# Order of the gated values: rounding copies between the gate's Silu calls, the last group's residual term moved back, output products begun at tile 2

## The chip, the cores and the metric

The kernel runs on one core of one Trainium2 chip. The metric is the device time of one launch in microseconds (us). Three runs of the kernel before gave 1465.18, 1459.09 and 1467.58 us, a median of 1465.18. One more execution was recorded by the profiler; it took 1461.18 us, of which 1457.8 us are the profile's span.

## The reference

The program is one layer of a Perceiver-like network on x (16 batches, 64 tokens, 512 columns). Three blocks follow one another, each with a layer norm ahead and a residual sum behind it: cross-attention to 1601 context rows, a recurrent mixer, and a two-of-32 prototype layer. The change lies in the end of the mixer, which is this part of the reference:

```python
y = jnp.moveaxis(ys, 0, 1).reshape(Bsz, Tlen, DI)
y = (y + skip * value) * jax.nn.silu(gate)
return jnp.einsum('bti,oi->bto', y, W_out)
```

`gate` is the product of the normed x with the first 1024 rows of `W_in`, `value` the silu of a short convolution, and `ys` what the recurrence gives.

## The kernel before, in words

The mixer works on two halves of the batches (`hf` 0 and 1), 512 columns (time by batch) each. The 1024 inner rows are eight tiles of 128, the index `v` or, for the recurrence's output, the group `g`, both 0 to 7. All large products are taken in three passes of f16 parts: a value is written as a high half (a rounded f16 copy, made by ScalarE, scale 16) and a low half (what the rounding lost, made by VectorE).

Every engine has its own instruction list in a fixed order, written out by hand; semaphores tie the lists together. There is no planner. In each half, behind the loop over the eight groups, comes the stage that the change touches. Its steps are:

- TensorE, lines 894 to 910: eight gate products (`wide`, line 905, whose matmuls are on line 696), v = 0 to 7, 12 matmuls each, into PSUM bank `v % 6`. After v = 5 it does `kernels(NG-1)` (line 836, 128 small matmuls on banks 6 and 7). Gate product 6 waits for Silu 0 and product 7 for Silu 1, as they write their banks again. After v = 7 it waits for Silu 5 (`s_gs`, 6) and does `outputs(NG-1)` (line 857, 64 small matmuls into bank 5), the last group's recurrence output.
- ScalarE, lines 1253 to 1260: eight Silu calls from the banks to `gate`, then eight Copy calls from `gtmp` to `vh`, the high halves (`s_ghi`). Each Copy waits for its gated value (`s_gy`).
- VectorE, lines 1739 to 1751: for each v the gated value `gtmp = val * gate` (line 1746; two buffers, `v % 2`), and right behind it the low half of v - 1 (`split_gated`, line 1637, which waits for the high half of v - 1 and counts up `s_glo`). A gated value from v = 2 on waits for both halves of v - 2 (the semaphores stand at v - 1). Ahead of v = 2 stands `outputs(NG-1)` (line 1669): it adds `skip * value` to the bank that TensorE's `outputs` filled, writes it to `val[:, 7]` and counts up `s_yv`.
- TensorE, lines 912 to 933: the output product, in two quarters of the inner rows, `q` = 0 (v 0 to 3) and `q` = 1 (v 4 to 7). Each has four token tiles t of 12 matmuls into bank t (line 930). It waits for both halves of the four values (`s_ghi`, `s_glo`), and `q` = 0 also for all eight Silu calls, since banks 0 and 1 hold gate products 6 and 7. In half 1, between t = 1 and t = 2 of `q` = 1, it waits for `s_yv` and does the transposes of the next layer norm (line 502) for the first four token tiles.
- VectorE then adds the output to x (line 1756) as each t of `q` = 1 is done; in half 0 it first does the second part of the recurrence's last chunk (`chunk`, lines 1592 and 1595, 16 instructions), in half 1 the layer norm's moments and first two normed tiles (lines 1297 to 1313).

SyncE loads the f16 weights, one chunk for four gate products or for one quarter; a chunk's load is issued when the products of the chunk two before it are done (line 405). GpSimd waits for gate product 7 of half 0 and then loads the normed x of half 1. Half 1 begins on TensorE with the value products (line 696) right behind the output product of half 0.

Of the kernel before, what the change touches and what calls it, by code (L numbers as in the profile page):

```python
# [25 lines left out]
ACT = mybir.ActivationFunctionType  # L26
# [12 lines left out]
VC = DI // P  # L39
NG = 8  # L40
# [10 lines left out]
XS, WS = 16.0, 256.0  # L51
# [24 lines left out]
def wait(eng, sem, n):  # L76

    if isinstance(n, int) and n <= 0:
        return
    eng.wait_ge(sem, n)  # L80


def build(nc, x_in, ctx_in, w_in, wkv_in, wp_in, proto_in, protot_in, bias_in, conv_in, dwb_in, skip_in, alog_in,
          dtb_in, temp_in, out):
    es = ExitStack()
    with es:
# [3 lines left out]
        def sem(name):  # L90
            return es.enter_context(nc.semaphore(name))
# [35 lines left out]
        def carve(n, dt=F32):  # L127
            a = cursor[0]
            cursor[0] += n
            assert cursor[0] <= words, cursor  # L130
            v = arena[:, a:a + n]
            return v if dt == F32 else v.bitcast(dt)
# [28 lines left out]
        vh = carve(VC * HT // 2, F16).rearrange("p (v t) -> p v t", v=VC)  # L161
# [28 lines left out]
        gtmp = bt  # L190
# [74 lines left out]
        s_bt, s_k, s_kk, s_yp, s_yv = sem("b_ready"), sem("kernel_products"), sem("kernel_masked"), sem("y_products"), sem("y_ready")  # L265
        s_ct = sem("c_ready")
        s_kh, s_ye = sem("kernels_of_two_heads"), sem("y_of_even_batches")
        s_gp, s_gs, s_gy, s_ghi, s_glo = sem("gate_products"), sem("gate_silu"), sem("gated"), sem("gated_hi"), sem("gated_lo")
# [21 lines left out]
        def later_spread(hf, g):  # L290

            u = SUB * hf + 2 + g // 2
            return u if g % 2 == 1 and u < 2 * SUB else None
# [25 lines left out]
        def chunk_at(half, n):  # L319

            return 2 + half * HCHUNKS + n
# [22 lines left out]
        def weights_there(pe, s):  # L344
            if s < 2:
                pe.wait_ge(s_wlo, 2)
            else:
                pe.wait_ge(s_w16[s % 2], 32 * (s // 2))
# [139 lines left out]
        def _(pe):  # L488
            mm = nc.tensor.matmul

            def bank(b):
                return ps[:, b, :]

            def layer_norm(k):
                var, stdd, xnr, tr, hi, lo = ln_sems[k]
                xn, banks = LN[k]
                for i in range(4):
                    pe.wait_ge(xnr, i + 1)
                    wait(pe, hi, i - 1)
                    wait(pe, lo, i - 1)  # L500
                    for c in range(DC):
                        last = nc.tensor.transpose(bank(banks[i % 2])[:, c * P:(c + 1) * P],
                                                   xn[:, i % 2, c * P:(c + 1) * P], ident[:, :])
                    last.then_inc(tr, 1)
# [270 lines left out]
            for hf in range(2):  # L775
# [136 lines left out]
                for q in range(2):  # L912
                    s = chunk_at(hf, 4 + 2 * NG + q)
                    weights_there(pe, s)
                    hi = wh[:, s % 2, :].rearrange("p (k n) -> p k n", k=4)
                    lo = wl[:, s % 2, :].rearrange("p (k n) -> p k n", k=4)
                    pe.wait_ge(s_ghi, 8 * hf + 4 * q + 4)
                    pe.wait_ge(s_glo, 8 * hf + 4 * q + 4)
                    if q == 0:
                        wait(pe, s_gs, 8 * (hf + 1))  # L920
                    for t in range(4):
                        if hf == 1 and q == 1 and t == 2:

                            pe.wait_ge(s_yv, 2 * NG)
                            pe.wait_ge(s_lg, 2 * NG)
                            layer_norm(4)
                        k = 0
                        for a, b in ((vh, hi), (vh, lo), (vl, hi)):
                            for c in range(4):
                                last = mm(bank(t), a[:, 4 * q + c, t * P:(t + 1) * P], b[:, c, :],  # L930
                                          start=(q == 0 and k == 0), stop=(q == 1 and k == 11))
                                k += 1
                        last.then_inc((s_oq, s_op)[q], 1)
# [66 lines left out]
        def _(act):  # L1000
            n = [0]
            f = nc.scalar.activation

            def link(ins):
                n[0] += 1
                ins.then_inc(s_act, 1)
                act.wait_ge(s_act, n[0])
# [197 lines left out]
            for hf in range(2):  # L1205
                if hf:
                    act.wait_ge(s_bt, 8 * hf)
                    last_tap(hf, 0)
                    for v in range(VC):
                        if v + 1 < VC:  # L1210
                            last_tap(hf, v + 1)
                        silu(hf, v)
                nc.scalar.preload_act_table_set("natural_log_exp_and_others")
                for g in range(NG):
                    G = NG * hf + g
                    u = later_spread(hf, g)

                    def norm():

                        act.wait_ge(s_ss, G + 1)  # L1220
                        wait(act, s_rn, 64 * G)
                        f(rc, ps[:, 4, :], ACT.Ln, bias=tiny[:, 0:1]).then_inc(s_lg, 1)
                        act.wait_ge(s_lg, G + 1)
                        link(f(rc, rc, ACT.Exp, scale=0.5))
                        link(f(rc, rc, ACT.Ln, bias=tiny[:, 1:2]))
                        f(rc, rc, ACT.Exp, scale=-1.0).then_inc(s_rc, 1)

                    act.wait_ge(s_ut, G + 1)
                    wait(act, s_yp, G - 1)
                    f(ut[g % 2], ps[:, 6, :].rearrange("p (b i) -> p b i", b=4), ACT.Copy).then_inc(s_utc, 1)  # L1230
                    if u is not None:
                        spread(u, 0)
                        spread(u, 1)
                    for j in range(4):
                        N = 4 * G + j
                        act.wait_ge(s_bp, N + 1)
                        wait(act, s_normed, G)
                        f(rn[:, j, :], ps[:, j, :], ACT.Square, scale=UNS).then_inc(s_sq, 1)  # L1238

                        if j == 0 and u is not None:  # L1240
                            for m in range(2, 4):
                                spread(u, m)
                        if j < 2:
                            wait(act, s_bt, G)
                        else:
                            wait(act, s_craw, G)
                        f(raw[:, j, :], ps[:, j, :], ACT.Copy, scale=UNS).then_inc(s_raw, 1)
                    norm()
                    act.wait_ge(s_det, G + 1)
                    link(f(d[:, 1, :], d[:, 1, :], ACT.Ln))  # L1250
                    link(f(d[:, 1, :], d[:, 1, :], ACT.Exp, scale=-1.0))
                    f(d[:, 0, :], d[:, 1, :], ACT.Copy, scale=-1.0).then_inc(s_dinv, 1)
                for v in range(VC):
                    act.wait_ge(s_gp, 8 * hf + v + 1)
                    wait(act, s_bt, 8 * hf + 8)
                    wait(act, s_ct, 8 * hf + 8)
                    f(gate[:, v, :], ps[:, v % 6, :], ACT.Silu, scale=UNS).then_inc(s_gs, 1)
                for v in range(VC):
                    act.wait_ge(s_gy, 8 * hf + v + 1)
                    f(vh[:, v, :], gtmp[:, v % 2, :], ACT.Copy, scale=XS).then_inc(s_ghi, 1)  # L1260

            layer_norm(4, xch)
            layer_norm(5, xch, 4)
# [7 lines left out]
            for q in range(2):  # L1271
                act.wait_ge(s_wtt, q + 1)
                f(wt[0:NP, 4 * q:4 * q + 4, :], ps[0:NP, 6, :].rearrange("p (t n) -> p t n", t=4), ACT.Copy,
                  scale=XS * WS).then_inc(s_wt, 1)
            for t in range(8):
# [3 lines left out]
                  scale=XS).then_inc(s_hhi, 1)  # L1279
# [3 lines left out]
        def _(dve):  # L1283
# [350 lines left out]
            for hf in range(2):  # L1634
# [29 lines left out]
                def outputs(g):  # L1664

                    G = NG * hf + g
                    dve.wait_ge(s_yp, G + 1)
                    o = val[:, g, :].rearrange("p (t b) -> p t b", b=HB)
                    V.scalar_tensor_tensor(o, o, skip[:, g:g + 1], ps[:, 5, :].rearrange("p (b t) -> p t b", b=HB), ALU.mult,
                                           ALU.add).then_inc(s_yv, 1)  # L1670
# [66 lines left out]
                    if 0 < g < NG - 1:  # L1737
                        outputs(g - 1)
                for v in range(VC):
                    if v == 2:  # L1740
                        outputs(NG - 1)
                    dve.wait_ge(s_gs, 8 * hf + v + 1)
                    if v >= 2:
                        dve.wait_ge(s_ghi, 8 * hf + v - 1)
                        dve.wait_ge(s_glo, 8 * hf + v - 1)
                    V.tensor_tensor(gtmp[:, v % 2, :].rearrange("p (b t) -> p t b", b=HB),
                                    val[:, v, :].rearrange("p (t b) -> p t b", b=HB),
                                    gate[:, v, :].rearrange("p (t b) -> p t b", b=HB), ALU.mult).then_inc(s_gy, 1)
                    if v:
                        split_gated(v - 1)  # L1750
# [124 lines left out]
```

## Time and profile before

| what | value |
|---|---|
| median of 3 runs | 1465.18 us (1459.09 to 1467.58) |
| profiled execution, own time | 1461.18 us |
| its span | 1457.8 us |
| TensorE matmul, busy share of the span | 90% |
| VectorE | 68% |
| ScalarE | 41% |
| mean granted TensorE clock | 0.926 of full speed |

The busy share is a mean over the span. The times of the timeline and windows rows below are microseconds from the start of the span. A square bracket at the end of a row is the time that the engine stood idle ahead of it and what ended this.

### The profile page before, as it was taken

To read this page: it belongs to the slowest core of one execution; us is meant where nothing else is said; L and a number is where in the kernel's file an instruction comes from. 1 tells how busy PE (TensorE), PEld (TensorE's weight loads), DVE (VectorE), ACT (ScalarE), POOL (GpSimd) and SP (SyncE) were. 2 spreads that over 40 slices of the span, in tenths; PEclk is the share of its full clock that TensorE was granted. 3 is DMA by queue.
4 is the path that set the end of the run, shared out by engine and by line. 5 is a ranking of instruction groups with operands and counts; after the bars stand their busy time and mean duration, and the time that the engine had idled before them with its cause. 6 is when DMAs were issued, how large, how long until landed. Compare 5 with 4: busy or idle time off the path is not lost.

```text
span 1457.8 us, 27139 instructions
## 1 busy us (share of the span) xinstructions
PE 1315.9 (90%) x11474; PEld 618.0 (42%) x11474; DVE 987.8 (68%) x1642; ACT 595.3 (41%) x1088; POOL 239.3 (16%) x186
## 2 busy tenths in 40 slices
PE   4699999999999999995779899998989999998788
PEld 3234344434444443352334455544335454544343
DVE  6766677777776776367877887788616787456542
ACT  5255455555555555524533233332333333322220
POOL 5576444454410000000300000000000000000000
PEclk9799999999999999997898899998999999988879
DMA  7868666555532300001132233432224333332101
GB/s 266 315 251 311 229 226 224 207 216 207 207 121 91 120 2 1 1 30 58 58 123 83 79 122 112 114 95 87 91 91 121 96 124 96 129 110 73 62 16 43
DMA packets 52632, 182.62 MB, mean 125 GB/s; under 512 B 6496, under 2 KB 6880, under 8 KB 50464
## 3 DMA queue, kind: packets, MB, share of 16 engines
q1 hardware_dynamic: 50928, 178.58, 35.6%
q8 instruction: 90, 1.47, 0.4%
q0 software_dynamic: 576, 2.10, 0.4%
q10 hardware_dynamic: 1008, 0.23, 0.1%
q14 instruction: 30, 0.25, 0.1%
HBM read 148.37 MB, written 32.51 MB: 124 GB/s over the span
## 4 chain that ended last, share of the span: by engine, by line
PE 73%; DVE 19%; ACT 3%; issue 2%; DMA 2%; SPq 0%; DVEq 0%; ACTq 0%
PE ps L797 18%; PE ps L601 13%; PE ps L541 7%; PE ps L588 6%; PE ps L572 6%; PE ps L696 5%; PE ps L836 4%; PE ps L930 3%; DVE arena L1595 2%; DVE arena L1592 2%; DVE arena L1395 2%; PE ps L994 1%; DVE arena L1425 1%; PE ps L617 1%; PE ps L525 1%
## 5 line engine op out<-in xcount | busy, mean ns | idle before, releaser
L1425 DVE TENSOR_REDUCE arena<-ps 128x1 f32<-128x802 f32 x256 | 248.6, 989 | 142.4 <-PE ps L572 140.9
L1093 ACT ACTIVATE arena<-ps 128x512 f32<-128x512 f32 (+1 forms) x416 | 228.9, 597 | 163.2 <-PE ps L588 161.2
L797 PE MATMUL ps<-arena,wh 128*128 128x512 f16 x1024 | 253.3, 404 | 7.7 <-ACT arena L1169 5.3
L797 PEld LDWEIGHTS ps<-arena,wh 128*128 128x128 f16 x1024 | 103.4, 103 | 141.6 <-issue 33.2
L588 PE MATMUL ps<-arena 104*128 104x512 f16 (+1 forms) x416 | 157.8, 391 | 0.3 <-ACT arena L1093 0.3
L601 PE MATMUL ps<-arena 128*32 128x256 f32 (+1 forms) x1664 | 135.2, 397 | 3.9 <-DVE arena L1444 3.9
L572 PE MATMUL ps<-arena 96*128 96x401 f16 x512 | 133.5, 345 | 5.0 <-issue 2.9
L601 PE MATMUL ps<-arena,ones 128*32 128x256 f32 (+1 forms) x1664 | 130.3, 385 | 0.0
L797 PE MATMUL ps<-arena,wl 128*128 128x512 f16 x512 | 121.0, 379 | 0.0
L468 POOL TENSOR_TENSOR wl<-wst,wh 128x1024 f16<-128x1024 f32 x50 | 107.0, 2140 | 4.2
L541 PE MATMUL ps<-arena 128*64 128x400 f32 (+1 forms) x512 | 102.8, 548 | 1.6 <-DVE arena L1407 1.6
L1238 ACT ACTIVATE arena<-ps 128x512 f32<-128x512 f32 x64 | 38.4, 600 | 131.8 <-PE ps L797 98.7
L1706 DVE TENSOR_TENSOR wst<-wst,arena 128x2048 f32<-128x2048 f32 x16 | 36.7, 2292 | 69.7 <-DMA arena<-norm_rows 69.7
L1592 DVE TENSOR_TENSOR arena<-arena 128x128 f32<-128x128 f32 x256 | 77.6, 303 | 8.7
L1595 DVE TENSOR_TENSOR arena<-arena 128x128 f32<-128x128 f32 x256 | 75.9, 296 | 8.7
L464 POOL TENSOR_SCALAR wh<-wst 128x1024 f16<-128x1024 f32 x50 | 52.7, 1054 | 176.6 <-DMA wst<-in_w 174.8
L797 PEld LDWEIGHTS ps<-arena,wl 128*128 128x128 f16 x512 | 50.1, 98 | 60.4
L836 PEld LDWEIGHTS ps<-arena 32*64 32x64 f32 x2048 | 67.2, 217 | 18.6 <-issue 14.5
L836 PE MATMUL ps<-arena 32*64 32x64 f32 x2048 | 73.1, 307 | 2.1 <-issue 0.9
L588 PEld LDWEIGHTS ps<-arena 104*128 104x128 f16 (+1 forms) x416 | 40.9, 99 | 77.0 <-ACT arena L1093 48.9
L572 PEld LDWEIGHTS ps<-arena 96*128 96x128 f16 x512 | 45.5, 100 | 60.6 <-issue 30.6
L601 PEld LDWEIGHTS ps<-arena,ones 128*32 128x32 f32 (+1 forms) x1664 | 54.9, 112 | 37.1 <-issue 2.1
(242 smaller groups left out, 1668.3 us busy)
## 6 DMA issues: line engine op xcount, KB each, us to landing
arena<-in_ctx SPq DMA_DIRECT2D x16, 3202.0 KB, 12.0
wst<-in_w SPq DMA_DIRECT2D x52, 512.0 KB, 6.9
wh<-w SPq DMA_DIRECT2D x46, 512.0 KB, 3.6
wl<-w SPq DMA_DIRECT2D x46, 512.0 KB, 4.6
arena<-norm_rows SPq DMA_DIRECT2D x64, 256.0 KB, 5.0
w<-wh SPq DMA_DIRECT2D x48, 256.0 KB, 4.5
w<-wl SPq DMA_DIRECT2D x48, 256.0 KB, 5.3
norm_rows<-arena SPq DMA_DIRECT2D x16, 256.0 KB, 2.0
```

The lines of the kernel that those rows point to most:

```text
L468: nc.gpsimd.tensor_tensor(wl[:, d, lo], st, wh[:, d, lo], ALU.subtract).then_inc(s_wlo, 1)
L541: last = mm(ps[64 * r:64 * r + 64, kv_bank(b, p), 0:n], wkv[:, c, :], ctx[b % 2][:, c, k0:k0 + n], start=(c == 0), stop=(c == DC - 1))
L572: last = mm(ps[:, o + e, 0:KB], qs[0:96, b * 1024 + i * P:b * 1024 + (i + 1) * P], ks[b % 3][0:96, k0:k0 + KB], start=True, stop=True)
L588: mm(ps[0:nk, n % 2, :], ks[b % 3][0:104, kt * P:kt * P + nk], qs[0:104, b * 1024 + q * 512:b * 1024 + q * 512 + 512], start=True, stop=Tr ...
L601: last = mm(ps[32 * j:32 * j + 32, PVB, 256 * h:256 * h + 256].rearrange("p (c t) -> p c t", c=DC), a, pr[k % 2][0:nk, :].rearrange("p (c ...
L696: last = mm(dst, a[:, c, cols], b[:, c, :], start=(k == 0), stop=(k == 3 * DC - 1))
L797: last = mm(bank(j), a[:, c, j % 2, :], b[:, c, :], start=(k == 0), stop=(k == 3 * VC - 1))
L836: last = mm(ps[T * e:T * e + T, 6 + h % 2, col:col + T], one_batch(bt[32 * h:32 * h + 32, j, :], 2 * bp + e), one_batch(ct[32 * h:32 * h + ...
L1093: f(pr[k % 2][0:nk, 512 * q:512 * q + 512], ps[0:nk, n % 2, :], ACT.Exp, scale=SC).then_inc(s_exp, 1)
L1425: V.tensor_reduce(mxp[:, n // 2, n % 2:n % 2 + 1], ps[:, o:o + 2, 0:KB], AX.XY, ALU.max).then_inc(s_itemfree, 1)
L1592: V.tensor_tensor(rm.rearrange("p j (r s) -> p j r s", r=2), w[:, :, t, :].rearrange("p j (r s) -> p j r s", r=2), (coef if u else coef0)[ ...
L1595: V.tensor_tensor(w[:, :, t + 1, :], w[:, :, t, :], rm[:, ::-1, :], ALU.add).then_inc(s_rec, 1)
```

## The change

There are three edits. On ScalarE the Copy that makes high half v - 2 now stands behind Silu v (v = 2 to 7), and the last two Copies behind the last Silu. On VectorE the last group's `outputs` moves from ahead of gated value 2 to ahead of gated value 7, with a wait for its own result. On TensorE the first quarter of the output product takes its tiles in the order 2, 3, 0, 1, and the wait for all eight Silu calls stands ahead of tile 0.

```diff
                     pe.wait_ge(s_ghi, 8 * hf + 4 * q + 4)
                     pe.wait_ge(s_glo, 8 * hf + 4 * q + 4)
-                    if q == 0:
-                        wait(pe, s_gs, 8 * (hf + 1))
-                    for t in range(4):
+                    for t in ((2, 3, 0, 1), range(4))[q]:
+                        if q == 0 and t == 0:
+                            pe.wait_ge(s_gs, 8 * (hf + 1))
...
+                def gated_hi(v):
+
+                    act.wait_ge(s_gy, 8 * hf + v + 1)
+                    f(vh[:, v, :], gtmp[:, v % 2, :], ACT.Copy, scale=XS).then_inc(s_ghi, 1)
+
                 for v in range(VC):
                     act.wait_ge(s_gp, 8 * hf + v + 1)
                     wait(act, s_bt, 8 * hf + 8)
                     wait(act, s_ct, 8 * hf + 8)
                     f(gate[:, v, :], ps[:, v % 6, :], ACT.Silu, scale=UNS).then_inc(s_gs, 1)
-                for v in range(VC):
-                    act.wait_ge(s_gy, 8 * hf + v + 1)
-                    f(vh[:, v, :], gtmp[:, v % 2, :], ACT.Copy, scale=XS).then_inc(s_ghi, 1)
+                    if v >= 2:
+                        gated_hi(v - 2)
+                for v in range(VC - 2, VC):
+                    gated_hi(v)
...
                 for v in range(VC):
-                    if v == 2:
+                    if v == VC - 1:
                         outputs(NG - 1)
+                        dve.wait_ge(s_yv, NG * (hf + 1))
                     dve.wait_ge(s_gs, 8 * hf + v + 1)
```

## Rows read from the trace of the kernel before

**Rows 1.** The page's head and the granted clock in 40 equal slices, in tenths.

```profile
span 1457.8 us, 27139 instructions
PEclk9799999999999999997898899998999999988879
```

**Rows 2.** Chain of waits: start, length, engine, what is written, line, count.

```profile
1008.26 23.68 PE ps L930 x96
1346.09 18.54 PE ps L930 x72
```

**Rows 3.** Order of time, ScalarE, half 0: start, length, engine, line, operation, out<-in, count, [idle].

```profile
990.62 1.28 ACT L1257 ACT_TABLE_LOAD   x1 [14.24 <-DVE arena L1718]
991.92 3.05 ACT L1257 ACTIVATE arena<-ps 128x512 f32<-128x512 f32 x6
...
1000.68 0.60 ACT L1257 ACTIVATE arena<-ps 128x512 f32<-128x512 f32 x1 [1.99 <-PE ps L696]
1001.17 1.14 ACT L1260 ACTIVATE arena<-arena 128x512 f16<-128x512 f32 x2
```

**Rows 4.** Order of time, VectorE, half 0.

```profile
996.92 1.93 DVE L1746 TENSOR_TENSOR arena<-arena 128x512 f32<-128x512 f32 x2
1001.83 0.69 DVE L1637 SCALAR_TENSOR_TENSOR arena<-arena 128x512 f16<-128x512 f32 x1 [2.97 <-ACT arena L1260]
1002.44 0.74 DVE L1669 SCALAR_TENSOR_TENSOR arena<-arena,skip,ps 128x512 f32<-128x512 f32 x1
1003.10 1.02 DVE L1746 TENSOR_TENSOR arena<-arena 128x512 f32<-128x512 f32 x1
...
1007.33 0.68 DVE L1637 SCALAR_TENSOR_TENSOR arena<-arena 128x512 f16<-128x512 f32 x1
...
1013.26 0.69 DVE L1637 SCALAR_TENSOR_TENSOR arena<-arena 128x512 f16<-128x512 f32 x1 [0.18 <-ACT arena L1260]
```

**Rows 5.** Order of time, TensorE, half 0.

```profile
1000.57 1.39 PE L857 MATMUL ps<-arena 64*32 64x64 f32 x64
1008.26 1.86 PE L930 MATMUL ps<-wh,arena 128*128 128x512 f16 x4 [6.30 <-ACT arena L1260]
```

**Rows 6.** Order of time, TensorE, half 1.

```profile
1338.40 1.39 PE L857 MATMUL ps<-arena 64*32 64x64 f32 x64
1346.09 1.87 PE L930 MATMUL ps<-wh,arena 128*128 128x512 f16 x4 [6.30 <-ACT arena L1260]
...
1364.47 1.04 PE L502 MATMUL ps<-ident,arena 128*128 128x128 f32 x8
```

**Rows 7.** Order of time, VectorE, half 1.

```profile
1332.83 1.91 DVE L1746 TENSOR_TENSOR arena<-arena 128x512 f32<-128x512 f32 x2
1339.66 0.69 DVE L1637 SCALAR_TENSOR_TENSOR arena<-arena 128x512 f16<-128x512 f32 x1 [4.92 <-ACT arena L1260]
...
1366.41 0.69 DVE L1324 SCALAR_TENSOR_TENSOR arena<-ps,arena 128x512 f16<-128x512 f32 x1 [9.28 <-ACT arena L1021]
```

**Rows 8.** Windows: stretch, length, busy of PE, PEld, DVE, ACT, POOL, clock, DMA, GB/s.

```profile
990.50:995.30 4.80, 4.74 (x131) 4.22 (x129) 4.29 (x16) 4.33 (x7) 0.00 (x0) 1.00 0.02 3
1000.50:1008.20 7.70, 1.37 (x65) 0.98 (x64) 5.97 (x9) 3.53 (x6) 1.16 (x2) 0.71 0.75 272
1008.20:1014.00 5.80, 5.74 (x14) 2.05 (x15) 5.35 (x8) 1.90 (x3) 0.00 (x0) 0.50 0.01 3
1331.50:1338.30 6.80, 6.80 (x28) 2.63 (x24) 3.05 (x3) 0.60 (x1) 0.00 (x0) 0.76 0.00 0
```

**Rows 9.** Order of time, ScalarE, the value stage of half 1.

```profile
1040.47 0.69 ACT L1162 ACTIVATE wst<-ps,conv_w 128x512 f32<-128x512 f32 x1 [1.35 <-PE ps L696]
1041.06 0.71 ACT L1167 ACTIVATE arena<-wst,conv_b 128x512 f32<-128x512 f32 x1
1041.80 0.63 ACT L1169 ACTIVATE arena<-arena 128x512 f16<-128x512 f32 x1
```

**Rows 10.** The page's DMA issues: count, KB each, us to landing.

```profile
wl<-w SPq DMA_DIRECT2D x46, 512.0 KB, 4.6
```

## The prediction

> **What bounds the kernel now.** I read four views, in this order. The page's head says that the span is 1457.8 us, and its clock row shows TensorE's clock a step below full in many slices, not in long stretches [rows 1]. The chain of waits, which leads back from the last instruction, shows what the stage of the change is worth: in both halves the output product stands in the chain as one block, and it ends later by exactly as much as it starts later [rows 2]. The order of time of the three engines then shows why it starts when it does, and the windows show the clock around it.
>
> In half 0 TensorE ends its last small product at 1001.96 (1000.57 + 1.39), then stands idle for 6.30 us and begins the output product at 1008.26 [rows 5]. It needs the high and low halves of gated values 0 to 3. VectorE had gated values 0 and 1 ready at 998.85 [rows 4], but the first Copy on ScalarE comes at 1001.17, behind Silu 7, which waits for gate product 7 and starts at 1000.68 [rows 3]. So VectorE idles for 2.97 us ahead of the first low half, and then the residual term of the last group, started at 1002.44, holds gated value 2 back until 1003.10 [rows 4]. Low half 3 starts at 1007.33 and takes 0.68, so it ends at 1008.01; TensorE follows 0.25 us later. Half 1 has the same form with a longer hole: gated value 0 starts at 1332.83, the first low half at 1339.66 after 4.92 us of idling [rows 7], and the output product at 1346.09 after 6.30 us of idle TensorE [rows 6].
>
> **What the change gives in half 0.** With Copy 0 behind Silu 2, it is bound by gated value 0 alone. Silu 0 to 2 are over before 994 (six took 3.05 us from 991.92 [rows 3]). The two gated values from 996.92 take 1.93 together and one takes 1.02 [rows 4], so the first ends at 997.94 and Copy 0 (0.63, from the 1.14 for two with a step of 0.51 [rows 3]) runs to 998.60. Low half 0 follows gated value 1, whose next instruction can start at 998.68 (997.81 + 0.87, the step from a gated value to the low half behind it). Gated value 2 starts 0.80 later, at 999.48, against 1003.10 before: 3.62 us earlier. From there to low half 3 VectorE does the same instructions as before, 4.23 us (1007.33 - 1003.10 [rows 4]). TensorE thus starts at 999.48 + 4.23 + 0.68 + 0.25 = 1004.64, **3.6 us earlier**.
>
> Can the other lists keep up? ScalarE now has one Silu and one Copy for each step of 1.68 us of VectorE: 0.51 + 0.63 = 1.14 us, and each Copy is free to start when its gated value ends. Walked through: Silu 3 starts at 998.5, Silu 4 at 999.4, Silu 5 behind Copy 2 at 1001.05, Silu 7 at 1004.4. None is late for its gated value. But Silu 5 used to be done by 995 and TensorE waits for it ahead of `outputs`: these 64 products move from 1000.57 to about 1001.9 and end at 1003.3, 1.3 us ahead of the new start at 1004.64. Were that cover gone, they would cost their 1.3 us. Silu 7 ends at 1005.0; the old tile order would have waited 0.4 us for it, while tiles 2 and 3 first (24 matmuls, over 5 us) hide it. The residual term (0.74, step 0.65) and its new wait (0.80 instead of 0.66 to the next start) are still on VectorE, but behind low half 5. The last low half starts at 999.48 + 10.16 + 0.65 = 1010.3, against 1013.26, and the second quarter needs it only when the first is through, at 1015 at the earliest. The recurrence steps behind it move up by 3.0 us too and end near 1016, ahead of the first output tile at 1017. Behind the moved residual term on VectorE stand gated value 7, two low halves and this chunk, and nobody waits for them before that. The weights of the second quarter, asked for when gate product 7 is done, take 4.6 us [rows 10], with GpSimd's two loads beside them; the window's DMA share of 0.75 up to 1008.20 [rows 8] puts their end before that, 7 us ahead of 1015. Later loads are asked for by TensorE's own counts and move with it.
>
> **Half 1.** There are no recurrence steps here, so gated value 0 starts at 1332.83 right behind the mask, whatever ScalarE does. By the same steps gated value 2 starts 2.56 us later (999.48 - 996.92), at 1335.39, low half 3 ends 4.91 us on, at 1340.30, and TensorE starts at 1340.55 against 1346.09: **5.5 us earlier**. Silu 5 ends at 1337.6, ahead of `outputs` at 1338.40, so this one isn't delayed. Silu 6 and 7 start behind Copies 3 and 4, at 1338.6 and 1340.3, in time for their gated values at 1342.1 and 1344.4. What is late next? After 72 matmuls TensorE wants the first normed tiles. VectorE had them at about 1357.1 and then idled 9.28 us for TensorE's transposes [rows 7]; its work moves up by 5.0, to 1352.1, and TensorE arrives at 1356.0. Four us remain.
>
> **The clock.** The output product has 96 matmuls in half 0 and 72 in half 1 up to the transposes; 24 more took 23.68 - 18.54 = 5.14 us, 0.214 each [rows 2]. At this step 96 take 20.6, so 3.1 us of each block are lost at its head. The windows say to what: the clock falls from 1.00 (2.4 GHz) in the idle time, a mean of 0.71, and is at 0.50 (1.2 GHz) for the first 14 matmuls [rows 8]. Ahead of the fall TensorE had 7.7 us with small products and idle only. That stretch shrinks to 4.1 us in half 0 (1000.5 to 1004.64) and to 2.2 us in half 1 (1338.3 to 1340.55). The nearest rows for 4.1: 4.8 us of small products from 990.50 kept 1.00, while like ones ahead of 1331.50 were followed by a mean of 0.76 over 6.8 us [rows 8], which is 3.3 us at half speed or 1.6 us lost. No row of these shows a fall after 2.2 us. So half 1 keeps its full clock and saves 3.1; its bounds are 0 and 3.1. For half 0 the bounds are -0.4 (as long a slow stretch as before, with a bit more work in it) and 3.1, and I take the middle, 1.5, since the two nearest rows go either way.
>
> Sum: 3.6 + 5.5 + 3.1 + 1.5 = **13.7 us**, of which 9.1 come from the order alone. Against the profiled execution's own 1461.18 that gives 1447.5, against the median 1465.18 1451.5. That execution lies 4.0 below the median but inside the three runs' range; the mean of the four is 1463.3, less 13.7 is 1449.6. I forecast **1450**.
>
> **Rivals.** (1) *The order gains, the clock doesn't.* The small-product stretches and the idle time still pull the clock down in both halves, and only 9.1 us are left: 1463.3 - 9.1 = 1454. For it speaks that 4.1 us are near the lengths that were followed by a fall; against it the 2.2 us of half 1. Chance 0.17. (2) *Half the gain is taken back later.* The earlier start meets something else on the way, as the weights of the second quarter, or slow stretches of the clock in the eight groups of half 1 fall otherwise than in this execution (the three runs differ by 8.5 us with one and the same program). That leaves 3 to 7 us: 1458. Against it: behind the stage every list waits for TensorE, as the covers above show. Chance 0.12. (3) *Slower: table loads.* If Silu and Copy needed different tables, each change between them would cost a load of 1.28 us [rows 3], two per value. A value would take 0.60 + 0.63 + 2.56 = 3.8 us on ScalarE instead of 1.14, more than VectorE's 1.68, from which point it decides. Copy 3 then ends at 998.6 + 3 x 3.8 = 1010.0 in half 0, low half 3 at 1010.7, TensorE starts at 1010.9, 2.7 later than now; in half 1 the same walk from 1334.5 ends at 1346.8, 0.7 later. Together 3.4 slower, 1467. Against it: in the value stage Copy, Silu and Copy start 0.59 and 0.74 us apart, with no load between [rows 9], and the Copies of before stood behind Silu 7 by 0.49 [rows 3]. The Trainium skill, in "ScalarE: Activation LUTs", Table sets: the hidden batching unit, advises to do all work of one table set before switching, which speaks against interleaving. The same section says that cheap functions such as copy are in every set, and by this the trace agrees with its 0.59 and 0.74. Chance 0.02. (4) *No change*, because a wait that I have placed wrongly ends last in both halves: 1463. Chance 0.02. The forecast has 0.67.
>
> **How the numbers follow.** A measurement here tells a change from none at about 0.5%, 7.3 us. The forecast (13.7) is beyond it, the first rival (9.1) mostly, the second within. Allowing for the runs' own spread: faster 0.81, same 0.16, slower 0.03. The forecast's own range is 1463.3 less 10.5 to 18, 1445 to 1453. The whole range goes to the second rival's end above and for the clock's chance a little below: 1443.5 to 1458.5.
>
> **What would show it.** In half 0: Copy 0 right behind gated value 0 and before Silu 3; `outputs` on TensorE about 1.3 us later against gate product 7; the idle ahead of line 930 down from 6.30 to about 1.4 us; VectorE without its 2.97 us. In half 1: idle ahead of line 930 at about 0.8 us instead of 6.30, no 4.92 us on VectorE, a granted clock of 1.00 through the block, and 72 matmuls in 15.4 to 15.9 us. The wait of VectorE for the first transposes stays, near 6 us. I am wrong if a table load stands between Silu and Copy, if TensorE's wait names Silu, or if the next stage's chain no longer starts with TensorE.

## The result, and the profile after

The changed kernel takes 1447.97 us (median of 4 runs, 1443.47 to 1454.55) against 1465.10 us of the kernel before (4 runs, 1459.09 to 1467.58). The ratio is 0.990, with a 95% interval of 0.987 to 0.9929. The medians lie 17.1 us apart; the ratio makes it 14.7 us. The forecast was 1450, the range 1443.5 to 1458.5. Measured once more (e1 below), the changed kernel gave a ratio of 0.9893 (0.9872 to 0.9913), 15.7 us.

The profiled execution after took 1454.55 us. It is the slowest of its four, and its span is only 6.6 us shorter than the one before. The page's head and clock row, which answer to [rows 1]; the last slices are higher now:

```profile
span 1451.2 us, 27139 instructions
PEclk9799999999999999998798899998999999999989
```

The chain of waits has the two output products again, as in [rows 2]. They start at other times, and the second takes 15.69 us instead of 18.54:

```profile
1012.92 22.56 PE ps L930 x96
...
1343.68 15.69 PE ps L930 x72
```

ScalarE in half 0, in order of time (columns as in [rows 3]; L1256 is the Copy, L1262 the Silu). Copy 0 stands behind gated value 0 and ahead of Silu 3, and no table load comes between them:

```profile
998.88 1.28 ACT L1262 ACT_TABLE_LOAD   x1 [15.25 <-DVE arena L1724]
1000.18 1.58 ACT L1262 ACTIVATE arena<-ps 128x512 f32<-128x512 f32 x3
1006.25 0.63 ACT L1256 ACTIVATE arena<-arena 128x512 f16<-128x512 f32 x1 [4.49 <-DVE arena L1753]
1006.79 0.58 ACT L1262 ACTIVATE arena<-ps 128x512 f32<-128x512 f32 x1
1007.26 0.62 ACT L1256 ACTIVATE arena<-arena 128x512 f16<-128x512 f32 x1
```

VectorE in half 0, answering to [rows 4] (L1753 gated value, L1643 low half, L1675 the moved residual term). The first low half follows its gated value without the 2.97 us of idling:

```profile
1005.18 1.94 DVE L1753 TENSOR_TENSOR arena<-arena 128x512 f32<-128x512 f32 x2
1006.96 0.68 DVE L1643 SCALAR_TENSOR_TENSOR arena<-arena 128x512 f16<-128x512 f32 x1
1007.77 1.06 DVE L1753 TENSOR_TENSOR arena<-arena 128x512 f32<-128x512 f32 x1
...
1016.09 0.74 DVE L1675 SCALAR_TENSOR_TENSOR arena<-arena,skip,ps 128x512 f32<-128x512 f32 x1
1016.86 1.04 DVE L1753 TENSOR_TENSOR arena<-arena 128x512 f32<-128x512 f32 x1
...
1361.16 0.69 DVE L1330 SCALAR_TENSOR_TENSOR arena<-ps,arena 128x512 f16<-128x512 f32 x1 [5.74 <-ACT arena L1021]
```

The last row is half 1's wait for the first transposes: 9.28 us in [rows 7], 5.74 now. TensorE in both halves, answering to [rows 5, 6]; the 6.30 us of idle time ahead of each output product are 1.14 and 0.78:

```profile
1010.38 1.39 PE L857 MATMUL ps<-arena 64*32 64x64 f32 x64
1012.92 1.18 PE L930 MATMUL ps<-wh,arena 128*128 128x512 f16 x4 [1.14 <-ACT arena L1256]
...
1341.50 1.39 PE L857 MATMUL ps<-arena 64*32 64x64 f32 x64
1343.67 1.02 PE L930 MATMUL ps<-wh,arena 128*128 128x512 f16 x4 [0.78 <-ACT arena L1256]
...
1359.21 1.04 PE L502 MATMUL ps<-ident,arena 128*128 128x128 f32 x8
```

Windows of the same execution (columns as in [rows 8]). In half 0 the clock is down again for part of the block's head; in half 1 it stays at 1.00:

```profile
1012.90:1017.00 4.10, 4.08 (x12) 1.59 (x13) 3.93 (x6) 1.76 (x4) 0.00 (x0) 0.59 1.00 406
1343.60:1359.20 15.60, 15.53 (x72) 7.12 (x73) 10.82 (x20) 3.94 (x7) 0.00 (x0) 1.00 0.33 123
```

To compare executions that enter the stage at different times, I count from the start of gated value 0. The table, in us, is worked out from the orders of time of all kernels run. "Start" is from gated value 0 to the first matmul of the output product. "Block" is from there to the first value product of half 1 (half 0, 96 matmuls) or the first transpose (half 1, 72). "Tail" is from that transpose to the end. "Between" is from gated value 0 of half 0 to that of half 1, less start and block of half 0.

| kernel | start 0 | block 0 | between | start 1 | block 1 | tail |
|---|---|---|---|---|---|---|
| before | 11.34 | 23.52 | 301.1 | 13.26 | 18.38 | 93.3 |
| before, e11 | 12.58 | 23.22 | 304.3 | 13.17 | 18.35 | 93.3 |
| changed | 7.74 | 22.40 | 300.6 | 7.73 | 15.54 | 92.0 |
| changed, e1 | 7.73 | 23.59 | 301.3 | 7.75 | 15.54 | 91.9 |
| e2 half 0 only | 7.73 | 20.72 | 302.0 | 12.61 | 18.07 | 93.5 |
| e3 half 1 only | 12.89 | 22.09 | 300.9 | 7.74 | 17.08 | 92.6 |
| e4 old tile order | 8.36 | 23.46 | 301.0 | 8.37 | 17.22 | 93.2 |
| e5 before, filled | 12.67 | 20.71 | 298.0 | 12.65 | 15.53 | 92.6 |
| e6 residual alone | 11.79 | 23.46 | 304.4 | 12.83 | 16.92 | 92.2 |
| e7 residual at 3 | 10.49 | 22.41 | 303.2 | 11.25 | 17.73 | 93.3 |
| e8 late low halves | 6.20 | 20.72 | 302.7 | 6.95 | 15.55 | 92.6 |
| e9 late start | 11.12 | 22.07 | 302.9 | 11.12 | 17.79 | 93.3 |
| e10 late start, filled | 11.13 | 20.72 | 300.1 | 11.14 | 15.54 | 93.3 |
| e12 as e6 | 11.71 | 23.42 | 304.4 | 12.81 | 16.89 | 92.2 |

From gated value 0 of half 0 to the end, the changed execution is 14.8 us shorter than the one before (460.9 against 446.1). Its earlier part, in which nothing was changed, happened to be 8.3 us longer (gated value 0 at 1005.18 against 996.92). That is why the two spans differ by 6.6 only. Each kernel has a second trace: the kernel before took 464.9 us for the same stretch in e11, the changed one 447.8 in e1. The four differences are 14.8, 13.0, 18.9 and 17.1 us, 16.0 in the mean.

### The profile page after: what moved, and what is told of

The parts are those of the page before. It is cut to its first block, busy times and chain, and to the rows that moved or that the text cites. A ratio compares the mean times of both kernels' runs of the same rounds, so it can differ in the third digit from the quotient of the medians.

```text
span 1451.2 us, 27139 instructions
## 1 busy us (share of the span) xinstructions
PE 1309.1 (90%) x11474; PEld 616.4 (42%) x11474; DVE 992.6 (68%) x1642; ACT 594.5 (41%) x1088; POOL 238.8 (16%) x186
## 4 chain that ended last, share of the span: by engine, by line
PE 66%; DVE 23%; DMA 4%; ACT 3%; issue 2%; SPq 1%; DVEq 0%; ACTq 0%
PE ps L797 15%; PE ps L601 13%; PE ps L541 7%; PE ps L588 6%; PE ps L572 6%; PE ps L696 3%; DVE arena L1601 3%; DVE arena L1598 3%; PE ps L930 3%; PE ps L836 3%; DMA arena<-norm_rows 2%; DVE arena L1401 2%; PE ps L994 1%; DVE arena L1431 1%; PE ps L617 1%
## 5 line engine op out<-in xcount | busy, mean ns | idle before, releaser
L797 PE MATMUL ps<-arena,wh 128*128 128x512 f16 x1024 | 250.2, 401 | 7.7 <-ACT arena L1169 5.3
```

Of the source, the lines that this page charges most:

```text
L797: last = mm(bank(j), a[:, c, j % 2, :], b[:, c, :], start=(k == 0), stop=(k == 3 * VC - 1))
```

## The experiments

**The changed kernel again (e1).** No edit.

> The changed kernel once more, to see what one median of it is worth. Theory (order 9.1 us, clock about 3 to 6 us): 12 to 15 us below the kernel before of the same chip, ratio 0.990 to 0.992. Rival (the 17.1 us between the first medians hold something that the stage doesn't show, as a gain in the groups of half 1): again 17 us or more, ratio under 0.989. In the profile the idle time ahead of the output product is 1.1 us in half 0 and 0.8 us in half 1, whatever the rest does.

Measured: 1446.83 us, ratio 0.9893, 15.7 us below before. That lies between the theory's 12 to 15 and the rival's 17, and its interval (12.7 to 18.7) takes in both, so the run doesn't decide between them. The idle times were 1.48 us, where 1.1 was expected, and 0.87 us. This execution shows a step that the other didn't: TensorE's small products waiting for Silu 5, here for 1.19 us, hidden by the wait for the halves behind them:

```profile
1004.38 1.39 PE L857 MATMUL ps<-arena 64*32 64x64 f32 x64 [1.19 <-ACT arena L1262]
1007.25 1.86 PE L930 MATMUL ps<-wh,arena 128*128 128x512 f16 x4 [1.48 <-ACT arena L1256]
```

**One half alone (e2, e3).** All three edits, under a condition on the half (shown in part; the other half keeps the old lists):

```diff
-                    if v >= 2:
+                    if v >= 2 and hf == 0:      # e3: hf == 1
...
-                    if v == VC - 1:
+                    if v == (VC - 1 if hf == 0 else 2):
...
-                    for t in ((2, 3, 0, 1), range(4))[q]:
+                    for t in ((2, 3, 0, 1) if hf == 0 else range(4), range(4))[q]:
```

> All three edits in half 0 alone; half 1 as before. Theory: the output product of half 0 starts 3.6 us earlier against its first gated value (7.7 us instead of 11.3), half 1 keeps 13.3 us. Time 3.6 us and 0 to 3 us of clock below before, so 4 to 6 us, ratio about 0.9965. Rival (the earlier start of half 0 is taken back in the groups of half 1): 0 to 2 us. Rival (the clock of the groups of half 1 comes to lie better with the shift): over 8 us.

> All three edits in half 1 alone; half 0 as before. Theory: output product of half 1 starts 7.7 us behind its first gated value instead of 13.3, at full clock, so 5.5 + 3.1 = 8.6 us below before, ratio about 0.994. Rival (the first transposes behind the product wait for VectorE's layer norm instead): 4 to 6 us, with idle ahead of the first transposes. In the profile 72 matmuls at 0.214 to 0.216 us, 15.5 us.

Measured: half 0 alone 0.9964 (0.9944 to 0.9985), 5.3 us; half 1 alone 0.9942 (0.9923 to 0.9961), 8.5 us. Together 13.8, against 15.7 for both at once, within the intervals. The medians put the larger share in half 1, but the two intervals overlap. Neither half's gain is taken back: "between" and "tail" stay in their ranges. In half 1 the expected 15.5 us for the block weren't met, though the time came out as expected (8.6): start 1 gave 5.5 us, the block 1.3 and the tail 0.7. This is the head of the block in e3, from its order of time:

```profile
1339.53 1.39 PE L857 MATMUL ps<-arena 64*32 64x64 f32 x64
1342.36 1.86 PE L932 MATMUL ps<-wh,arena 128*128 128x512 f16 x4 [1.45 <-ACT arena L1258]
1344.02 1.77 PE L932 MATMUL ps<-wl,arena 128*128 128x512 f16 x4
1345.63 1.89 PE L932 MATMUL ps<-wh,arena 128*128 128x512 f16 x8
```

Four matmuls take 1.86 here and eight take 1.89 two rows on, so the clock was at half speed for the first. The small products and the idle time came to 2.8 us, against 2.2 us in the changed kernel's execution, where it held. The lists of half 1 are the same in both. What differed is gate product 6 ahead of them: it took 3.7 us here and 4.4 us there, so the small products came 0.65 us earlier, and the output product didn't.

**Old tile order (e4).** The changed kernel with the old loop and the wait for all Silu calls ahead of it.

```diff
-                    for t in ((2, 3, 0, 1), range(4))[q]:
-                        if q == 0 and t == 0:
-                            pe.wait_ge(s_gs, 8 * (hf + 1))
+                    if q == 0:
+                        wait(pe, s_gs, 8 * (hf + 1))
+                    for t in range(4):
```

> The changed kernel with the tiles of the first quarter in the order 0 to 3 again, and the wait for all eight Silu calls ahead of them. Theory: the wait for Silu 7 ends last, 0.5 to 0.8 us later than the halves in each half (Silu 7 ended at 1013.4 in the changed kernel's profile where the product began at 1012.92; in half 1 at 1344.2 against 1343.67); about 1.3 us slower than the changed kernel, 12 us below before. Rival (tile order is worth nothing, the wait is over anyway): equal starts. Rival (it also lengthens the idle time enough to bring the clock down in half 1): 4 us slower than the changed kernel.

Measured: 0.9922 (0.99 to 0.9945), 4.2 us above e1's ratio, though the two intervals overlap. The starts are 0.63 us later in both halves, as expected, but that is 1.3 us in all. The traces agree with the last rival: the wait names Silu now, the idle time is 1.40 instead of 0.87 us, and the clock falls in half 1 (block 17.22 instead of 15.54, 1.7 us). The tail is 1.3 us longer than e1's.

```profile
1336.88 1.45 PE L930 MATMUL ps<-wh,arena 128*128 128x512 f16 x4 [1.40 <-ACT arena L1262]
1338.12 1.91 PE L930 MATMUL ps<-wl,arena 128*128 128x512 f16 x4
```

**The clock by itself (e5).** The kernel before, with products that serve nothing in the idle time:

```diff
                 for q in range(2):
                     s = chunk_at(hf, 4 + 2 * NG + q)
+                    if q == 0:
+                        for _ in range((28, 28)[hf]):
+                            mm(bank(2), sel_1[0:96, 0:P], sel_a[0:96, 0:512], start=True, stop=True)
```

> The kernel before with 28 idle products (96 rows, 512 columns, into the bank of tile 2, overwritten later) on TensorE between the last group's outputs and the output product, in both halves; nothing else moved. They take 28 x 0.216 = 6.0 us of the 6.3 us of idle time. Theory (the clock is worth 3.1 us per half by itself): the output product starts as before, 11.3 and 13.3 us behind the first gated value, runs at full clock, 6 us below before, ratio 0.996. Rival (such products don't hold the clock, or it falls for another reason): no change. Rival (they hold it, but what they gain is waited for later): first product block 3 us shorter and no gain in time.

Measured: 0.994 (0.9916 to 0.9964), 8.8 us, more than the 6 expected, though its interval goes down to 5.3. Both blocks ran at full clock, 20.71 and 15.53 us, each 2.8 us less than before (23.52 and 18.38). The starts stayed with the old ScalarE order. The two blocks give 5.7 us. The table shows the rest against the row of before: "between" 3.1 us shorter, start 1 0.6 and tail 0.7, against a start 0 that is 1.3 longer. Whether the filling brought any of it isn't shown: "between" varies as much between traces without any edit in it.

```profile
1005.52 1.39 PE L857 MATMUL ps<-arena 64*32 64x64 f32 x64
1006.84 6.22 PE L916 MATMUL ps<-sel_a,sel 96*128 96x512 f16 x28
1013.34 1.02 PE L933 MATMUL ps<-wh,arena 128*128 128x512 f16 x4 [0.28 <-ACT arena L1263]
```

**VectorE's edit alone (e6, e12), and the kernel before against itself (e11).** In the kernel before only:

```diff
-                    if v == 2:
+                    if v == VC - 1:
                         outputs(NG - 1)
+                        dve.wait_ge(s_yv, NG * (hf + 1))
```

> The kernel before with VectorE's edit alone: the last group's residual term ahead of gated value 7, with its wait. Theory: gated value 2 no longer stands behind it, the output product starts 0.65 us earlier in each half, and the clock falls as before: 1.3 us below before, not to be told from none by time. The 2.97 and 4.92 us of VectorE's idle time ahead of the first low half stay. Rival (this edit is what brings the gain): 5 us or more.

> The kernel before itself, run as if it were a changed one. It shows what five rounds can tell from no change, beside the run with the residual term alone, whose 4.2 us stood against 0.9 us in its trace. Expected ratio 1.000, within 0.002. If it comes out at 0.997 or below, those 4.2 us are the method's own spread.

> VectorE's edit alone, once more, on the chip of the kernel before run as itself. Theory (0.45 to 0.65 us per half by the order of time): ratio 0.999, under 2 us from the kernel before itself. Rival (the edit does more than its place in the stage shows): 0.997 again, 4 us below it.

Measured: e6 0.9971 (0.9954 to 0.9988), e12 0.9972 (0.9956 to 0.9989), and the kernel before against itself 1.0003 (0.9988 to 1.0018). So no change shows as no change, and the edit is worth 4.1 us (1.6 to 6.7 by the two intervals) where 1.3 was expected. That expectation missed. The table shows where, twice alike: start 1 is 0.4 us shorter, block 1 1.5 us (16.92 and 16.89 against 18.38 and 18.35), and the tail 1.1 us (92.2 against 93.3). These add up to 3.0 of the 4.1. Why block 1 and the tail are shorter isn't shown. The idle time ahead of block 1 went from 6.30 to 5.86 us only, and in half 0 the same 0.44 us left block 0 as it was (23.46 and 23.42 against 23.52 and 23.22). In half 1 the slow stretch at the block's head ended about 7 matmuls in and not 13 or 14; e12:

```profile
1353.32 1.86 PE L930 MATMUL ps<-wh,arena 128*128 128x512 f16 x4 [5.86 <-ACT arena L1260]
1354.98 1.58 PE L930 MATMUL ps<-wl,arena 128*128 128x512 f16 x4
1356.40 1.89 PE L930 MATMUL ps<-wh,arena 128*128 128x512 f16 x8
```

The mean granted clock of all runs goes the same way: median 0.926 for the kernel before (e11), 0.9285 and 0.930 for this edit, 0.935 for the changed kernel (e1).

**ScalarE's edit needs VectorE's (e7).** By the lists it can't be made alone. With Copy v - 2 behind Silu v, Silu 5 stands behind Copy 2, which needs gated value 2. In the old place the residual term stands ahead of gated value 2; it needs TensorE's `outputs`, and these need Silu 5. These five would wait for one another in a ring, so this wasn't tried. The nearest kernel that can run has the residual term ahead of gated value 3:

```diff
-                    if v == VC - 1:
+                    if v == 3:
                         outputs(NG - 1)
                         dve.wait_ge(s_yv, NG * (hf + 1))
```

> The changed kernel with the residual term ahead of gated value 3 instead of 7. TensorE's outputs wait for Silu 5, Silu 5 stands behind Copy 2, and so VectorE has to wait with gated value 3 until outputs are done. Theory: in half 0, by the changed kernel's profile, Silu 5 ends about 4.8 us behind gated value 0's start, outputs take 1.4, then 0.8 for the residual term: gated value 3 starts 2 to 3 us later than in the changed kernel (where outputs wait for gate product 7 it is that product's end), the output product as much: 2.5 to 5 us slower for each half, so 5 to 10 us of the gain are lost. Rival (the place of the residual term hardly matters): within 1.5 us of the changed kernel.

Measured: 0.9956 (0.9938 to 0.9973), 9.2 us above e1's ratio, near the top of the 5 to 10 expected. The starts moved by 2.75 and 3.5 us, 6.3 together; block 1 lost another 2.2 by the clock. VectorE's order of time names the wait:

```profile
1005.48 0.68 DVE L1643 SCALAR_TENSOR_TENSOR arena<-arena 128x512 f16<-128x512 f32 x1
1008.29 0.75 DVE L1675 SCALAR_TENSOR_TENSOR arena<-arena,skip,ps 128x512 f32<-128x512 f32 x1 [2.14 <-PE ps L857]
1009.08 1.03 DVE L1753 TENSOR_TENSOR arena<-arena 128x512 f32<-128x512 f32 x1
```

**Low halves waited for later (e8).** The changed kernel with

```diff
                     pe.wait_ge(s_ghi, 8 * hf + 4 * q + 4)
-                    pe.wait_ge(s_glo, 8 * hf + 4 * q + 4)
...
                         for a, b in ((vh, hi), (vh, lo), (vl, hi)):
+                            if k == 8 and t == (2, 0)[q]:
+                                pe.wait_ge(s_glo, 8 * hf + 4 * q + 4)
```

> The changed kernel, but TensorE waits only for the four high halves ahead of a quarter, and for the low halves ahead of the third pass of its first tile, the first one that reads them. Theory: Copy 3 ends 1.6 us ahead of low half 3, so the idle time of 1.1 and 0.8 us ahead of the output product closes to nearly nothing; 0.7 to 1.1 us earlier per half and a better chance for the clock in half 0: 1.5 to 4 us below the changed kernel. Rival (the third pass waits as long as the start did before): the idle time moves from ahead of the first matmul to ahead of the ninth, same time.

Measured: 0.9895 (0.9874 to 0.9915), the same as e1's 0.9893, so the 1.5 to 4 us expected didn't show. In its trace the idle time is gone in both halves (starts 6.20 and 6.95, both blocks at full clock) and the rival's shift to the ninth matmul isn't seen. But "between" is 1.4 to 2.1 us longer than in the changed kernel's two traces and the tail 0.6 longer, which takes back a good part. Whether that is chance isn't shown, and each interval is some 3 us to either side. So this run settles nothing, and no version here beats the changed kernel clear of noise.

**The start moved back (e9, e10).** In the changed kernel, and in e10 with 18 products as in e5:

```diff
-                    pe.wait_ge(s_ghi, 8 * hf + 4 * q + 4)
-                    pe.wait_ge(s_glo, 8 * hf + 4 * q + 4)
+                    pe.wait_ge(s_ghi, 8 * hf + (6, 8)[q])
+                    pe.wait_ge(s_glo, 8 * hf + (6, 8)[q])
```

> The changed kernel, whose first quarter of the output product waits for the halves of gated values 0 to 5 instead of 0 to 3. Low half 5 ends 3.4 us behind low half 3, so the start moves back by 3.4 us in each half (11.1 us behind the first gated value). Theory (the start is on the path, and the longer idle time of 4.5 us also brings the clock down): 6.8 us later by order, 2 to 4 us by the clock, so 9 to 11 us slower than the changed kernel, ratio to before 0.996 to 0.999. Rival (the start has slack behind it): under 3 us slower. Rival (the clock falls in either kernel alike): 6.8.

> The same late start, with 18 idle products (3.9 us) on TensorE in the idle time. Theory: the start as late as in the run before, but at full clock in both halves: 6.8 us slower than the changed kernel less up to 1 to 2 us of clock that its half 0 still loses, so 5 to 6 us slower, and 4 us faster than the run with the bare wait, ratio to before 0.993 to 0.994. Rival (idle products cost as much as they give): equal to the bare wait.

Measured: e9 0.9976 (0.9961 to 0.9991), e10 0.9941 (0.9919 to 0.9963). Against e1's 0.9893 the late start costs 12.1 us bare and 7.0 us with the clock held. Both starts are 3.4 us later, 6.8 together. That is the 7.0 of e10, within some 4 us of uncertainty, and the rival of a start with slack behind it (under 3 us for e9) is out. It isn't shown to the microsecond, as e10's block 0 also ran at full clock and is 1.7 to 2.9 us shorter than the changed kernel's. Of the 5.1 us between e9 and e10 the two blocks hold 3.6. The bare one is a little dearer than the 9 to 11 expected, the filled one than its 5 to 6. Half 1 of e9 and then of e10:

```profile
1346.14 1.87 PE L930 MATMUL ps<-wh,arena 128*128 128x512 f16 x4 [4.12 <-ACT arena L1256]
1347.80 1.91 PE L930 MATMUL ps<-wl,arena 128*128 128x512 f16 x4
```

```profile
1333.44 4.06 PE L916 MATMUL ps<-sel_a,sel 96*128 96x512 f16 x18
1338.35 1.02 PE L933 MATMUL ps<-wh,arena 128*128 128x512 f16 x4 [0.85 <-ACT arena L1259]
1339.21 1.03 PE L933 MATMUL ps<-wl,arena 128*128 128x512 f16 x4
```

## Why the prediction was right, and which of its steps missed

The forecast gain was 13.7 us. By the table, the changed kernel's two traces against the two of the kernel before, the terms are 4.2 (start 0), 0.4 (block 0), 5.5 (start 1) and 2.8 (block 1), 12.9 in all, and 3.1 more lie in stretches that I had put at nothing (1.8 in "between", 1.3 in the tail). The waits and the path were right. That the total came out so near is in part luck: a start that was sized too small and stretches left out stand against a clock term that was sized too large.

- *The start in the changed kernel.* Predicted 7.72 us behind gated value 0 (1004.64 less 996.92) and 7.72 in half 1; measured 7.73 to 7.75 in four of four. Walking the instruction lists of three engines with steps from the trace gave this to some hundredths.
- *The start before, half 0.* This term was mis-sized. I took 11.34 us from one execution and got 3.6. There, gate product 6 ran at full clock. In the other executions with the old ScalarE order the clock was down at its head, Silu 7 came later, and the start was 12.58, 12.89 and 12.67. The term is 3.6 to 5.2 us. The change took the gate products off this path, so their clock no longer matters to the start: in the changed execution gate product 6 is slow too, and the start is 7.74 nevertheless. Its first eight matmuls in the traces before, e11 and after:

```profile
995.29 1.90 PE L696 MATMUL ps<-arena,wh 128*128 128x512 f16 x8
...
995.88 2.84 PE L696 MATMUL ps<-arena,wh 128*128 128x512 f16 x8
...
1003.44 3.56 PE L696 MATMUL ps<-arena,wh 128*128 128x512 f16 x8
```

- *The start, half 1.* Predicted 5.5, measured 13.26 less 7.73, 5.5. With the old order in half 1 the start was 13.17 in e11, 12.61 in e2 and 12.65 in e5, so this term too depends on the execution: 4.9 to 5.5.
- *The clock, half 1.* Predicted 3.1, measured 2.8 on the block (18.38 less 15.54). The step "half 1 keeps its full clock" held in both traces of the changed kernel, but not in e3 and e4, where the stretch of small products and idle time was 2.8 us and not 2.2 or 2.3. I had bounds of 0 and 3.1 and took the upper one into the sum.
- *The clock, half 0.* Predicted 1.5 as a middle; 1.1 in one trace and -0.1 in the other against 23.52, 2.8 in e2. All are inside the two bounds. The step missed something that the traces show: I took a stretch of 4.1 us ahead of the block, but its length follows gate product 6. Where that took 5.3 us (e2), small products and idle time came to 1.6 us and the block to 20.72; where it took 4.4 us (the changed kernel's first trace), 2.5 us and 22.40; where it took 2.8 us (e1), 2.9 us behind a wait of 1.2, and 23.59. In these three executions, the longer the clock was down in the gate product, the less it was down in the block. The two ends, e2's and e1's:

```profile
1003.88 1.39 PE L857 MATMUL ps<-arena 64*32 64x64 f32 x64
1005.52 1.02 PE L932 MATMUL ps<-wh,arena 128*128 128x512 f16 x4 [0.25 <-ACT arena L1258]
...
1008.91 1.91 PE L930 MATMUL ps<-wl,arena 128*128 128x512 f16 x4
1010.62 3.12 PE L930 MATMUL ps<-wh,arena 128*128 128x512 f16 x8
```

- *What else moved.* I priced nothing behind the blocks. The tail is 1.3 us shorter in both traces of the changed kernel. The work in it is the same; the granted clock in it was 0.87 before and is 0.90 after (columns as in [rows 8]):

```profile
1364.47:1457.79 93.32, 75.92 (x403) 36.48 (x401) 37.87 (x92) 18.32 (x40) 0.00 (x0) 0.87 0.10 36
...
1359.21:1451.25 92.04, 72.46 (x403) 35.46 (x401) 37.87 (x92) 18.20 (x40) 0.00 (x0) 0.90 0.10 36
```

  Nothing here shows why. The tail was 92.2 with VectorE's edit alone and 93.2 to 93.3 in e4, e7, e9 and e10, which have all of ScalarE's edit.
- *The covers.* All held: the small products' delay behind Silu 5 (1.19 us, seen in e1), the second quarter's halves and weights, the first transposes (5.74 us of wait left on VectorE, 6 predicted). What the tile order covers was mis-sized: I said 0.4 us for the wait for Silu 7, and e4 showed 0.63 per half in the starts, 1.7 in block 1 by the clock, and 4.2 us in the time, give or take some 4.
- *The rivals.* Table loads: none between Silu and Copy, which start 0.47 us apart (1006.79 and 1007.26). The Trainium skill says in "ScalarE: Activation LUTs", Table sets: the hidden batching unit, that cheap functions such as copy are in every table set; the trace agrees. Gain in the order alone: e10 keeps the clock and gives back 3.4 us of each start, and loses 7.0; e9 and e10 differ by 5.1. So both parts are real, and neither is the whole. Half the gain taken back: "between" and "tail" show nothing of it.

The traces and the times agree: 16.0 us in the mean of the four pairs of traces, 14.7 and 15.7 by the two ratios. One pair alone would have given anything from 13.0 to 18.9. What stays open is "between", the groups of half 1, which vary from 298 to 304 us with no edit in them, and the tail. Whether they move by an edit or by chance isn't shown.

## What to carry to other kernels

When a stage hands tiles through three engines, write the three lists side by side and look for an instruction that stands behind one it doesn't need: here eight Copies waited for the last Silu, and so for a matmul that had nothing to do with them. Before moving one list, follow its waits round: an interleaving on one engine may be impossible until another engine's instruction is moved. Idle time ahead of a large product block can cost twice, once as time and once as clock: filling 6.3 us of it made each block 2.8 us shorter (e5), and with only 1.4 us of it the block of half 1 was still 1.5 to 1.7 us longer than at full clock (e3, e4). And take the "before" distance from more than one execution if a clock stands in it.

## What the runs showed of the hardware that I had not expected

The length of the idle time alone doesn't say how long the slow head of the next block lasts. In half 1, 6.3 us of it went with 18.4 us for the block in the kernel before, 5.9 with 16.9 (e6 and e12 alike), but 4.2 with 17.7 (e7). Products of 96 rows that serve nothing hold the clock as well as real ones (20.71 and 15.53 us for the blocks in e5, 20.72 and 15.54 in e10). And VectorE's gated values 2 to 4 took 1.05 to 1.08 us with Silu and Copy taking turns beside them, where they took 1.02 to 1.03 before.
